# The last chunk's outputs made in rows, the accumulator turned by identity matmuls

## The diff under test

In the last chunk the outputs are made with tokens on the partitions (`output_rows`): the hidden units are the stationary operand and 512 columns of the weights move, and between these three matmuls of a tile four float32 matmuls of `acc` by the identity add the accumulated part, turned, into the same PSUM bank. So the last chunk has no addition into `acc` and no separate transposes. All statistics are now made by `bn_stats` on VectorE out of PSUM. The norm itself is shared anew: image 0 is normed by ScalarE from PSUM and finished by GpSimd (gain and addition); of images 1 and 2 VectorE subtracts the mean and multiplies by the gain in the PSUM bank, ScalarE scales, and GpSimd adds; image 3 is VectorE's to the end. The six banks are used in turn by two images, so images 2 and 3 wait until the banks of 0 and 1 are read out.

```diff
+        LATE = B - 1
+        stats = [sb(f"out_stats{k}", [P, NT, 6]) for k in range(B)]
+        moments = [sb(f"out_moments{k}", [P, NT, 2]) for k in range(B)]
...
-        def turned_bank(b, t):
-            return (NT * b + t) % 2 if b < B - 2 else ((2, 3, 0), (4, 5, 6))[b - B + 2][t]
+        def rows_bank(b, t):
+            return ((0, 1, 4), (5, 6, 7))[b % 2][t]
...
-                def turn_rows(b):
-
-
-                    pe.wait_ge(added, 2 * (B * (CHUNKS - 1) + b) + 2)
-                    if b == 0:
-
-                        pe.wait_ge(low, first_unit(CHUNKS - 1) + units(CHUNKS - 1))
+                def output_rows(b):
+
+                    c = CHUNKS - 1
+                    pe.wait_ge(low, first_unit(c) + units(c))
+                    pe.wait_ge(pool_low, B * (c - 1) + b + 1)
+                    pe.wait_ge(hid_low, B * c + b + 1)
+
+                    pe.wait_ge(added, 2 * (B * (c - 1) + b) + 2)
+                    slot = (B * c + b) % HIDDEN_SLOTS
                     for t, (at, n) in enumerate(TILES):
-                        if turned_bank(b, t) < 2 and NT * b + t >= 2:
-
-                            pe.wait_ge(turned, min(NT * b + t, NT * (B - 2)) - 1)
-                        for dc in range(DC):
-                            m = pe.transpose(ps[0:n, turned_bank(b, t), dc * P:(dc + 1) * P],
-                                             acc[:, b, dc, at:at + n], ident[:])
-                        m.then_inc(accT_mm, 1)
+                        if b == 0 and t == 2:
+
+                            pe.wait_ge(added, 2 * (B * c - 1) + 1)
+                        if b == 1 and t == 0:
+                            pe.wait_ge(added, 2 * B * c)
+                        if b == 2:
+
+                            pe.wait_ge(scaled, t + 1)
+                        if b == 3:
+                            pe.wait_ge(scaled, NT + t + 1)
+                        bank = ps[0:n, rows_bank(b, t), :]
+                        for k, (wk, hk) in enumerate(PARTS):
+                            m = pe.matmul(bank, hid[:, slot, hk, at:at + n], w2[c % 2][:, wk, b, :],
+                                          start=(k == 0), stop=(k == 2))
+                            if k == 0:
+                                for dc in range(DC):
+                                    pe.matmul(ps[0:n, rows_bank(b, t), dc * P:(dc + 1) * P], acc[:, b, dc, at:at + n], ident[:],
+                                              start=False, stop=False)
+                        m.then_inc(rows_mm, 1)
...
-                        outputs(c, b)
-                        if not more and b:
-                            turn_rows(b - 1)
-                turn_rows(B - 1)
+                        if more:
+                            outputs(c, b)
+                        else:
+                            output_rows(b)
...
-                        act.wait_ge(ff2_mm, 2 * (turn - HIDDEN_SLOTS) + 2)
+                        before = turn - HIDDEN_SLOTS - B * (CHUNKS - 1)
+                        act.wait_ge(*((rows_mm, NT * before + NT) if before >= 0 else (ff2_mm, 2 * (turn - HIDDEN_SLOTS) + 2)))
...
-                def copy_rows(b):
+                def root_of_variance(b):
+                    act.wait_ge(moments_ready, b + 1)
+                    nc.scalar.activation(std[b][:], moments[b][:, :, 1], ACT.Sqrt, bias=epsilon[:]).then_inc(std_ready, 1)
+
+                def normalise_rows(b):
+                    act.wait_ge(rstd_ready, b + 1)
                     for t, (at, n) in enumerate(TILES):
-                        act.wait_ge(accT_mm, NT * b + t + 1)
-                        sums_out = {"accum_out": row_sums[b][0:n, t:t + 1]} if b < B - 2 else {}
-                        nc.scalar.activation(y[b][0:n, t, :], ps[0:n, turned_bank(b, t), :], ACT.Copy,
-                                             **sums_out).then_inc(turned, 1)
-
...
+                        nc.scalar.activation(y[b][0:n, t, :], ps[0:n, rows_bank(b, t), :], ACT.Identity,
+                                             bias=shifts[0:n, t:t + 1], scale=rstd[b][0:n, t:t + 1]).then_inc(scaled, 1)
+
+                def scale_rows(b):
+                    act.wait_ge(rstd_ready, b + 1)
                     for t, (at, n) in enumerate(TILES):
-                        nc.scalar.activation(unused[t][0:n], y[b][0:n, t, :], ACT.Square,
-                                             bias=centres[b][0:n, t:t + 1],
-                                             accum_out=squares[b][0:n, t:t + 1]).then_inc(squared_rows, 1)
-
-                def normalise_rows(b):
-                    act.wait_ge(shifted, b + 1)
-                    for t, (at, n) in enumerate(TILES):
-                        nc.scalar.activation(y[b][0:n, t, :], y[b][0:n, t, :], ACT.Identity, bias=shifts[b][0:n, t:t + 1],
+                        act.wait_ge(gained, NT * (b - 1) + t + 1)
+                        nc.scalar.activation(y[b][0:n, t, :], ps[0:n, rows_bank(b, t), :], ACT.Copy,
                                              scale=rstd[b][0:n, t:t + 1]).then_inc(scaled, 1)
-
-                def root_of_variance(b):
-                    ready, done, count = (var_ready, std_ready, b + 1) if b < B - 2 else (late_var, late_std, b - B + 3)
-                    act.wait_ge(ready, count)
-                    nc.scalar.activation(std[b][:], var_eps[b][:], ACT.Sqrt).then_inc(done, 1)
...
                         if not more and b == 1:
-                            copy_rows(0)
-                        if not more and b == 2:
-                            copy_rows(1)
-                square_rows(0)
-                root_of_variance(0)
-                normalise_rows(0)
-                square_rows(1)
+                            root_of_variance(0)
+                            normalise_rows(0)
+                root_of_variance(1)
+                scale_rows(1)
                 root_of_variance(2)
-                root_of_variance(1)
-                normalise_rows(1)
+                scale_rows(2)
                 root_of_variance(3)
...
-                for b in range(B - 2):
+                for b in range(LATE):
                     pool.wait_ge(h2_ld[b], 16 * NT)
                     for t, (at, n) in enumerate(TILES):
                         pool.wait_ge(scaled, NT * b + t + 1)
                         if b == 0:
                             nc.gpsimd.tensor_tensor(y[b][0:n, t, :], y[b][0:n, t, :], norm_gain[0:n, :], ALU.mult).then_inc(multiplied, 1)
                             pool.wait_ge(multiplied, t + 1)
-                        else:
-                            pool.wait_ge(multiplied_late, t + 1)
                         nc.gpsimd.tensor_tensor(h2[b][0:n, t, :], h2[b][0:n, t, :], y[b][0:n, t, :],
...
+                def statistics(b):
+                    for t, (at, n) in enumerate(TILES):
+                        dve.wait_ge(rows_mm, NT * b + t + 1)
+                        mine.done(dve.bn_stats(stats[b][0:n, t, :], ps[0:n, rows_bank(b, t), :]))
+                    mine.settle()
+                    for t, (at, n) in enumerate(TILES):
+                        aggregate = dve.bn_aggr(moments[b][0:n, t, :], stats[b][0:n, t, :])
+                        if t < NT - 1:
+                            mine.done(aggregate)
+                        else:
+                            aggregate.then_inc(moments_ready, 1)
+                    mine.settle()
+                    dve.wait_ge(moments_ready, b + 1)
...
                 def shift(b):
+                    mine.done(dve.tensor_tensor(centres[:], zeros[:], moments[b][:, :, 0], ALU.subtract))
                     dve.wait_ge(std_ready, b + 1)
                     mine.done(dve.reciprocal(rstd[b][:], std[b][:]))
                     mine.settle()
-                    dve.tensor_tensor(shifts[b][:], centres[b][:], rstd[b][:], ALU.mult).then_inc(shifted, 1)
-
-                def statistics(b):
+                    dve.tensor_tensor(shifts[:], centres[:], rstd[b][:], ALU.mult).then_inc(rstd_ready, 1)
+
+                def invert(b):
+                    dve.wait_ge(std_ready, b + 1)
+                    dve.reciprocal(rstd[b][:], std[b][:]).then_inc(rstd_ready, 1)
+
+                def multiply_gain(b):
                     for t, (at, n) in enumerate(TILES):
-                        dve.wait_ge(accT_mm, NT * b + t + 1)
-                        mine.done(dve.bn_stats(stats[b % 2][0:n, t, :], rows_of(b, t, n)))
-                    mine.settle()
-                    for t, (at, n) in enumerate(TILES):
-                        mine.done(dve.bn_aggr(moments[b % 2][0:n, t, :], stats[b % 2][0:n, t, :]))
-                    mine.settle()
-                    dve.tensor_scalar(var_eps[b][:], moments[b % 2][:, :, 1], LN_EPS, None, ALU.add).then_inc(late_var, 1)
-
-                def multiply_by_gain(b):
-                    for t, (at, n) in enumerate(TILES):
-                        dve.wait_ge(scaled, NT * b + t + 1)
```

(71 more changed lines are left out.)

## The computation

```python
h = relu(x @ W1m[b].T + b1m[b])            # x: normed rows of image b, hidden width 2048
out = h @ W2m[b].T + b2m[b]
res = x + out                               # x here: the same normed rows
mu, var = res.mean(-1), res.var(-1)
final = h2 + (res - mu) / sqrt(var + 1e-5) * lng + lnb   # h2: the residual stream
```

## The kernel as it stood

| | |
|---|---|
| time, median of three | 730.71 us |
| the profiled execution: its time / span of its slowest core | 729.2 us / 727.4 us |
| spans of the 8 cores | 721.8 to 727.4 us |
| TensorE / VectorE / ScalarE / GpSimd busy over the span | 673 / 503 / 452 / 336 us |
| granted TensorE clock over the span, all cores | 0.943 to 0.947 |

### One profiled run, no edit

How to read it: one execution, slowest core, us unless ns; L and a number is a source line. 1 busy time by engine, 2 the same in 40 slices (tenths; PEclk the granted TensorE clock), 3 DMA queues, 4 the chain that set the end, 5 groups by cost and what they waited for, 6 DMA issues and landing times.

```text
span 727.4 us, 13110 instructions; the slowest of 8 cores (721.8 to 727.4 us)
## 1 busy us (share of the span) xinstructions
PE 672.9 (93%) x4736; PEld 616.3 (85%) x4736; DVE 503.3 (69%) x929; ACT 452.1 (62%) x1071; POOL 335.5 (46%) x261
## 2 busy tenths in 40 slices
PE   3688999999999899899999999999999999999980
PEld 2366877887877677799999999999999999999970
DVE  2477476467447636243778898889988899888757
ACT  2363760664287263223687878878788787887562
POOL 0321402121120200202777878778787787878315
PEclk9797999999999889956999999999999999999995
DMA  9900002100200170172847655675557755585103
GB/s 227 263 5 1 0 1 70 67 1 1 101 1 1 40 252 1 55 250 85 303 136 260 218 173 171 222 258 206 176 166 239 245 202 175 171 274 158 48 15 123
DMA packets 25218, 97.54 MB, mean 134 GB/s; under 512 B 3250, under 2 KB 3378, under 8 KB 21826
## 3 DMA queue, kind: packets, MB, share of 16 engines
q1 hardware_dynamic: 25154, 96.71, 40.8%
HBM read 89.98 MB, written 6.72 MB: 133 GB/s over the span
## 4 chain that ended last, share of the span: by engine, by line
PE 54%; DVE 2%; ACT 1%; issue 0%; DVEq 0%
PE ps L1139 25%; PE ps L1152 14%; PE ps L1173 13%; PE ps L1171 1%; DVE out_stats L1485 0%; PE ps L1202 0%; DVE tv_pool L1495 0%; DVE tv L1502 0%; PE ps L1189 0%; ACT sums L1269 0%; DVE products L1509 0%; ACT tv_pool L1257 0%; DVE tv L1509 0%; PE ps L1109 0%; DVE shifts L1480 0%
## 5 line engine op out<-in xcount | busy, mean ns | idle before, releaser
L1354 POOL TENSOR_TENSOR sums<-sums,products 128x512 f32<-128x512 f32 x210 | 273.6, 1330 | 110.3 <-ACT products L1298 97.9
L1139 PE MATMUL ps<-gates,tv 128*128 128x64 f32 x1536 | 192.1, 281 | 0.3 <-DVE ge L1388 0.3
L1139 PEld LDWEIGHTS ps<-gates,tv 128*128 128x128 f32 x1536 | 191.3, 201 | 0.9 <-issue 0.4
L1298 ACT ACTIVATE products<-tv_pool,pool_gates 128x256 f32<-128x256 f32 x420 | 187.7, 506 | 0.3 <-POOL sums L1354 0.3
L1228 ACT CAST w<-ps 128x512 fp32r<-128x512 f32 x98 | 57.5, 587 | 100.2 <-DVE ps L1415 98.0
L1173 PE MATMUL ps<-hid,w 128*128 128x274 f32 x768 | 112.7, 293 | 0.0
L1173 PEld LDWEIGHTS ps<-hid,w 128*128 128x128 f32 x768 | 102.2, 189 | 0.0
L1420 DVE TENSOR_TENSOR w<-ps,w 128x512 fp32r<-128x512 f32 x98 | 67.3, 687 | 24.1 <-ACT w L1228 23.3
L1438 DVE TENSOR_TENSOR acc<-ps,acc 128x546 f32<-128x546 f32 x120 | 83.4, 715 | 0.1
L1415 DVE TENSOR_TENSOR ps<-ps,base 128x512 f32<-128x512 f32 x98 | 67.5, 689 | 17.0 <-PE ps L1139 16.7
L323 POOL TENSOR_TENSOR h<-h,norm_bias 98x512 f32<-98x512 f32 (+1 forms) x12 | 15.0, 1283 | 136.8 <-DVE rows L756 136.8
(11 more groups left out here) (165 smaller groups left out, 925.9 us busy)
## 6 DMA issues: line engine op xcount, KB each, us to landing
tv<-tv_W SPq DMA_DIRECT2D x90, 512.0 KB, 7.4
tv_pool<-tv_W_pool SPq DMA_DIRECT2D x16, 1024.0 KB, 6.7
base<-shared_W SPq DMA_DIRECT2D x16, 512.0 KB, 6.1
raw_patches<-x SPq DMA_DIRECT2D x4, 588.0 KB, 5.3
x_scratch<-xT SPq DMA_DIRECT2D x2, 1096.0 KB, 6.1
x<-x_scratch SPq DMA_DIRECT2D x2, 1096.0 KB, 13.3
v<-w_qkv SPq DMA_DIRECT2D x2, 1024.0 KB, 15.5
tv<-tv_W SPq DMA_DIRECT2D x1, 2048.0 KB, 11.5
```

Of the source, the lines that this page charges most:

```text
L1139: m = pe.matmul(in_bank(c, k)[:, :, n * STRIPE:(n + 1) * STRIPE], lhs, gates[:], start=True, stop=True)
L1298: nc.scalar.activation(products[:, n // 2 % PRODUCTS, k], tv_pool[tc % 2][:, e], ACT.Copy, scale=pool_gates[:, 2 * pair + k, e:e + 1]).the ...
L1354: nc.gpsimd.tensor_tensor(total, total, products[:, m % PRODUCTS], ALU.add).then_inc(pooled, 1)
```

## A guess before measuring

The prediction took TensorE to bound the kernel until about 704 us, then VectorE. With TensorE ending at 714.0 and 8.7 us behind it, the span would end near 722.7, 4.7 earlier: 726.1 us, range 723.9 to 729.2.

## On the chip

The kernel now needs 0.83% less time.

The changed kernel takes 725.72 us, the median of four runs (723.61 to 725.8), against 731.36 us (730.14 to 732.39) for the kernel before in the same comparison. The ratio is 0.9917 with a 95% interval of 0.9892 to 0.9942, so it is faster by 0.8%. The profiled execution took 723.61 us, and its slowest core has a span of 721.8 us (727.4 before).

What follows compares the result with a forecast made beforehand.

Steps and rivals of the forecast that it cites:

- From about 704 us on, statistics, gains and scaling of whole images on VectorE set the end of the kernel before: End of the kernel before: VectorE's chain of waits runs from 706.27 to 724.04 us, and the last stores land at 727.4.
- For the rows of an image TensorE needs 4.9 us instead of the 3.1 of outputs and transposes: Last chunk on TensorE: four images at 4.9 us and hidden units of two at 1.7 end it at 714.0, not 706.7.
- the nine matmuls of 512 columns: Last chunk's outputs on TensorE: nine matmuls at 0.256 us each, 2.3 us in all per image.
- An identity matmul takes about 0.22 us: Last chunk on TensorE: a float32 matmul of 128 columns takes between 0.19 and 0.25 us, twelve 2.6 us per image.
- the strongest way to the other side: Identity matmuls alternating with float32r ones take 0.36 us each: TensorE ends 6.7 us later, time about 732.8 us.
- The PSUM banks of images 0 and 1 are read out long before images 2 and 3 want them: Last chunk's PSUM banks: those of images 0 and 1 should be free long before images 2 and 3 need them.
- TensorE sets the end up to its last matmul, and 8.7 us remain behind it: After TensorE's end: statistics 0.6, aggregation 0.3, gain 2.0, scaling with addition 2.0, landing 3.4; 8.3 us, with handoffs 8.7.
- GpSimd has 15 additions and products of 1.27 us: Norms on GpSimd: 15 operations of 1.27 us should finish image 2 around 717 us, off the path.
- The whole comes 4.7 us earlier: Whole kernel: the span ends near 722.7 us instead of 727.4, 4.7 us earlier.

## Looking back

### Why the prediction was right

The kernel before took 731.36 us, I predicted 726.1 us after the change with a range of 723.9 to 729.2, and it took 725.72 us (ratio 0.9917, interval 0.9892 to 0.9942).

**The main cause of the gain is the new sharing and order of the norms: VectorE has less of them left when TensorE ends (16.8 us of work before, 9.7 with the new norms alone, 5.2 in the full change), because it takes statistics and gains while TensorE is still at its last matmuls and no longer scales image 2.** That it is this half of the change, and not the product in rows, was shown by doing each half alone. With the old product, additions and transposes kept, and only the norms shared, ordered and banked anew, the kernel took 726.05 us against 730.2 for the kernel before beside it (ratio 0.9943, 0.9927 to 0.996), and VectorE's last instruction ended 34.5 us after the start of the last weight merge (which lies 6.4 us ahead of the last chunk's first output matmul), against 39.4 before and 33.9 in the full change. VectorE's work in the last chunk and behind it was nearly as much (24.7 us against 25.3), but more of it early: it took over the statistics of images 0 and 1 (3.9 us) where it had been idle, and gave the scaling of image 2 (2.1 us at the very end) to ScalarE and GpSimd. How much of the 4.9 us comes from starting earlier and how much from that handing over stays open; no kernel parted them. With only the product in rows and the norms as before, the kernel took 733.52 us, slower than before (ratio 1.0047, 1.003 to 1.0064), although VectorE had 4.5 us less to do. The Trainium skill says in "Perfetto Trace Analysis", Optimization Strategy, that where the most-contended engine changes over time, interleaving the regimes can pay; the run with the norms alone agrees, with 4.9 us.

The halves do not add: by VectorE's end, -4.9 us from the norms and +3.9 us from the rows would make -1.0, and together they made -5.55. The product in rows costs TensorE 6.3 us (its last matmul ends 28.4 us after the last merge instead of 22.1) and saves VectorE the additions. With the norms behind TensorE's end the cost outweighs the saving; with the norms interleaved, the saving outweighs the cost by 0.65 us (34.51 - 33.86, the same on all eight cores within 0.02). So the product in rows, which is most of the change on TensorE, gives little, and the times of the two kernels (726.05 and 725.72 us, from different comparisons) are too close to show it. This ledger of VectorE, from the first output matmul of the last chunk to its last instruction, shows how little its work alone tells:

| kernel | length, us | busy | idle |
|---|---|---|---|
| before | 33.04 | 25.28 | 7.76 |
| product in rows alone | 36.90 | 20.74 | 16.16 |
| norms alone | 28.14 | 24.73 | 3.41 |
| both (the change) | 27.50 | 19.83 | 7.67 |

Now the steps of the prediction.

- *From about 704 us on, statistics, gains and scaling of whole images on VectorE set the end of the kernel before, and most of that moves under TensorE's matmuls.* Right in the main, as above; the scaling of image 2 did not move but went to other engines.
- *For the rows of an image TensorE needs 4.9 us instead of the 3.1 of outputs and transposes, and it ends at 714.0.* Nearly right: it ended at 713.1, and an image took 4.7 us (three tiles that start 1.57 us apart). The term that was too large is the nine matmuls of 512 columns: 0.256 us each in the sum, while their records start 0.23 us apart where they follow each other, so 2.1 us instead of 2.3.
- *An identity matmul takes about 0.22 us, read between rows of 0.125 us for 64 columns and 0.328 us for 274.* The size was right by luck, and the reading was wrong. Those rows count records, and a true float32 matmul leaves two: the program issues 8 in a weight merge, and the row has 16; leaving 24 identity matmuls out took 48 records away (4,772 to 4,724). So the rows said 0.25 us for 64 columns and 0.656 for 274, and a reading between them by columns would have given about 0.37 us (an estimate from these rows), TensorE 7 us later, and a time near 733, the very case that I had named as the strongest way to the other side (0.36 us each, 732.8 us). Measured, an identity matmul cost 0.22 us: leaving 24 of them out ended TensorE 5.25 us earlier, and their records, two for each, start 0.109 us apart. Two errors cancelled: records counted as matmuls, and a price drawn from matmuls of other shapes.
- *The PSUM banks of images 0 and 1 are read out long before images 2 and 3 want them.* They were read in time, but not long before: TensorE never waited for them, but image 3's first bank was free only 1.5 us before TensorE wanted it (706.73 and 708.25), and with 24 identity matmuls of images 2 and 3 left out TensorE waited 1.08 us for ScalarE at that place.
- *TensorE sets the end up to its last matmul, and 8.7 us remain behind it.* The sum came out (37.08 - 28.38 = 8.70 us on the slowest core), but the cause did not hold, and that the number did is luck. With the identity matmuls of images 2 and 3 left out TensorE ended 3.95 us earlier and VectorE only 0.41 us. With those of images 0 and 1 left out, TensorE ended 5.25 us earlier and VectorE 5.12 us. So TensorE binds up to the hidden units of image 3; from there on VectorE has an unbroken chain of its own (gain 1, statistics 2, gain 2, statistics 3, gain 3, scaling), and both arrive at image 3's last tile within 0.23 us. The sum was right since the two chains happen to be that well balanced.
- *GpSimd has 15 additions and products of 1.27 us and finishes image 2 around 717, off the path.* The program has 12 (two for each tile of image 0, one for each tile of images 1 and 2), of 1.26 to 1.29 us. It ended at 716.3 (712.60 + 3.71), 2.3 us ahead of VectorE: the count was wrong, the place on the path right.
- *The whole comes 4.7 us earlier.* The time fell by 5.6 us (731.36 - 725.72), and so did the span of the slowest core. The 0.9 us between are TensorE, which ended at 713.1 and not at 714.0.

### What to carry to other kernels

Before making an engine's tail shorter, ask what of it could start earlier: here about as much work on VectorE (24.7 us for 25.3), with more of it early and 2.1 us of the latest handed to other engines, gave 4.9 us, and 4.5 us less work with the rest left at the old place gave a slower kernel. Here the change that makes the feeding engine slower paid only once the fed engine's late work had moved under it (-0.65 us with the new norms, +3.9 without), so judge the two halves together. When two chains meet within a fraction of a microsecond, a sum along either gives the right end and says nothing about which one to shorten next: take work out of one of them and see what the end does. And count the records of a group against the instructions in the program before a duration is divided.

### What the runs showed of the hardware

- True float32 matmuls leave two records each, a float32 transpose one (the change takes out 48 transposes and 12 output matmuls and puts in 48 identity matmuls, and 4,736 records became 4,772). Inside a group, records of the identity matmuls (128 columns) start 0.109 us apart, those of the transposes (128 columns) 0.109 us, and those of the weight merge (64 columns) 0.112 us. The loads of the merge took about as long as its matmuls (`PEld` 191.2 us beside `PE` 192.0 over the span of the changed kernel). So up to 128 columns the column count is not what sets the pace here; that the weight load does is only argued, not tried.
- A transpose of the same tile was therefore cheaper: 24 in 2.78 us, 0.116 us each, against 0.22 us for the identity matmul that turns and adds in one. The Trainium skill advises in "Perfetto Trace Analysis", Transposes, to transpose with a transpose rather than with a standard matmul; the prices here agree. What speaks for the matmul is the addition on VectorE that it saves, and that was worth it by 0.65 us only.
- VectorE's operation on two SBUF operands was slow when it began beside GpSimd. This is the view of the tile `tv_pool` in the kernel before (duration min/median/max in ns):

```profile
L1495 DVE TENSOR_TENSOR tv_pool<-tv_pool,norm_gain x3: 680/1002/1745, 714.6 to 716.1; 98x512 f32<-98x512 f32 x2, 77x512 f32<-77x512 f32 x1
```

  In order of time they took 1.00, 0.68 and 1.75 us. The longest is the tile with the fewest rows; it and the first began while a GpSimd addition was under way, the middle one did not, on all eight cores. In the kernel with the product in rows alone GpSimd was idle on six cores when the first began, and there it took 0.68 us; on the other two GpSimd was at an addition, and it took 1.02. In the changed kernel VectorE's multiplication by the gain has its rows in PSUM and took 0.73 to 0.76 us each time, with GpSimd at work beside it. The Trainium skill says in "SBUF — State Buffer", SBUF: two separate sides, that a VectorE operation with two SBUF inputs and a GpSimd operation that reads SBUF exclude each other for a whole instruction; these times agree. Part of the gain of the new sharing is this: three such multiplications took 3.27 us before, and the gain of an image from PSUM takes 2.07, though it is not the same operation.
- TensorE's clock was granted in full (1.00, the level of 2.4 GHz) throughout the last chunk in both kernels, and 0.50 (1.2 GHz) in the landing, after TensorE had stopped. The mean over the span rose from 0.943 to 0.947 before to 0.951 to 0.958 after; as TensorE has no work behind its last matmul, I read this as a consequence of the shorter idle tail, which gave no time.
